# A graph attention layer: a group of masks and high products, and the mean's product, taken forward in the order of the engines

### What does this kernel compute?

```python
h = jnp.maximum(_layernorm(x, axis=-1), 0.0)
x = x + _L0_gnn_ref(h, adj, 1, W_gcn, W_att, a_att)

# in _L0_gnn_ref, c = 1:
logx = logmap0(x, c)
tmp = concat([0, logx[:, 1:] @ W_gcn])
h_in = logmap0(proj(expmap0(tmp, c), c), c)
h = h_in @ W_att                                # 4096 x 128
e = h @ a_att[:F_] + (h @ a_att[F_:]).T
att = softmax(where(adj > 0, e, MASK_FILL), axis=1)   # adj: 4096 x 4096
emb = proj(elu(att @ h), c)
out = expmap0(sigmoid(logmap0(emb, c)), c)
```

### What was edited?

Group 1's masks move on VectorE from behind squares(7) and corrections(0) to ahead of low(6), and the interleaved generator that had no steps there is dropped. On TensorE, high_part(1) moves from behind probes(6) to behind probes(5), ahead of transposes(6); the sums of the first batch move behind transposes(6); three idle products are added ahead of high_part(0); and mean_products(0) goes ahead of high_part(6). On ScalarE, mean_row(0) goes behind corrections(7).

```diff
@@ ScalarE
             mean_column(0)
             corrections(6)
+            corrections(7)
             mean_row(0)
-            corrections(7)
             squared_probes(0)
@@ VectorE
             run(centre(7), islice(second, 2))
+            run(masks_of(1))
             low(6)
             some(second, 1)
             low(7)
             some(second, 1)
             run(squares(7), islice(second, 2))
             corrections(0)
-            run(masks_of(1), islice(second, 0))
             some(second, 3)
@@ TensorE
             pe.matmul(pWsq, ones[:, :], wsq[:, :], start=True, stop=True).then_inc(wsq_made, 1)
+            idle_products(3)
             high_part(0)
+            probes(5)
+            high_part(1)
+            transposes(6)
             pe.wait_ge(c_split, 1)
             for n in range(SPLIT):
                 sum_of_all(n)
-            probes(5)
-            transposes(6)
             transposes(7)
             probes(6)
-            high_part(1)
             probes(7)
             low_part(0, 1)
@@ TensorE
             low_part(3, 4)
+            mean_products(0)
             high_part(6)
-            mean_products(0)
             low_part(4, 5)
```

### What did one profiled run look like?

How to read it: one execution, slowest core, us unless ns; L and a number is a source line. 1 busy time by engine, 2 the same in 40 slices (tenths; PEclk the granted TensorE clock), 3 DMA queues, 4 the chain that set the end, 5 groups by cost and what they waited for, 6 DMA issues and landing times.

```text
span 60.3 us, 1111 instructions; the slowest of 8 cores (59.2 to 60.3 us)
## 1 busy us (share of the span) xinstructions
PE 35.7 (59%) x298; PEld 20.6 (34%) x298; DVE 43.9 (73%) x208; ACT 42.8 (71%) x166; POOL 13.4 (22%) x37
## 2 busy tenths in 40 slices
PE   0000356958999475987999999999988800000000
PEld 0000345842725351784344474434427500000000
DVE  0039999799999999999999999961725794117600
ACT  2603889999999999999969899409314679995000
POOL 4300099900003100000032683007500000044000
PEclk9999999999999999955556999999999995555555
DMA  0897989999999999999999991000000000000330
GB/s 0 181 203 129 290 306 283 250 163 177 169 160 177 171 188 160 158 166 158 158 185 166 158 193 35 0 0 0 0 5 0 0 0 0 0 11 0 92 103 0
DMA packets 2889, 6.92 MB, mean 115 GB/s; under 512 B 320, under 2 KB 832, under 8 KB 2880
## 3 DMA queue, kind: packets, MB, share of 16 engines
q0 software_dynamic: 1152, 4.19, 43.0%
q1 hardware_dynamic: 1584, 2.49, 16.0%
q10 hardware_dynamic: 144, 0.13, 0.6%
HBM read 10.75 MB, written 0.26 MB: 183 GB/s over the span
## 4 chain that ended last, share of the span: by engine, by line
DVE 41%; PE 29%; ACT 15%; DMA 5%; issue 3%; DVEq 0%
PE bank L923 25%; DVE sb_z L514 9%; DVE sb_arena L533 7%; DMA sb_xs<-x 5%; DVE sb_pairs L508 5%; ACT sb_arena L297 3%; DVE sb_e L775 2%; ACT sb_decay L435 2%; DVE sb_arena L658 2%; ACT sb_decay L450 2%; ACT sb_arena L309 2%; ACT sb_zT L303 2%; DVE sb_res L815 1%; PE bank L929 1%; PE bank L1021 1%
## 5 line engine op out<-in xcount | busy, mean ns | idle before, releaser
L909 PE MATMUL bank<-sb_id,sb_arena 128*128 128x128 f16 x64 | 7.4, 292 | 8.2 <-DVE sb_arena L533 8.1
L336 ACT ACTIVATE sb_zlo<-sb_arena,sb_delta 128x128 f16<-128x128 f16 x32 | 9.9, 388 | 0.2 <-DVE sb_delta L652 0.2
L923 PE MATMUL bank<-sb_arena 128*128 128x512 f16 x32 | 9.3, 418 | 1.1 <-DVE sb_arena L658 1.1
L658 DVE TENSOR_SCALAR sb_arena<-sb_raw,sb_whi 128x512 f16<-128x512 bf16 x32 | 9.7, 337 | 0.0
L508 DVE BATCH_NORM_STATS2 sb_pairs<-sb_xs 128x6 f32<-128x256 f32 x16 | 6.3, 419 | 3.9 <-DMA sb_xs<-x 3.9
L909 PEld LDWEIGHTS bank<-sb_id,sb_arena 128*128 128x128 f16 x64 | 5.8, 133 | 9.7 <-issue 7.0
L923 PE MATMUL bank<-sb_arena,sb_zlo 128*128 128x512 f16 x32 | 8.6, 410 | 0.0
L309 ACT ACTIVATE sb_arena<-sb_z 128x127 f32<-128x127 f32 x28 | 8.2, 296 | 0.0
L303 ACT ACTIVATE sb_zT<-bank 128x1024 f16<-128x1024 f16 x8 | 8.0, 1005 | 0.0
L514 DVE TENSOR_SCALAR sb_z<-sb_xs,sb_pairs 128x128 f32<-128x128 f32 x32 | 7.8, 279 | 0.0
L297 ACT ACTIVATE sb_arena<-sb_z 128x512 f16<-128x512 f32 x8 | 5.0, 622 | 3.5 <-DVE sb_z L514 3.5
(11 more groups left out here) (136 smaller groups left out, 61.9 us busy)
## 6 DMA issues: line engine op xcount, KB each, us to landing
sb_raw<-adj POOLq DMA_DIRECT2D x8, 512.0 KB, 17.2
sb_xs<-x SPq DMA_DIRECT2D x7, 256.0 KB, 7.7
sb_w_all<-weights SPq DMA_DIRECT2D x1, 257.0 KB, 5.7
out<-sb_res SPq DMA_DIRECT2D x2, 128.0 KB, 2.6
sb_xs<-x ACTq DMA_DIRECT2D x1, 128.0 KB, 3.4
sb_xs<-x SPq DMA_DIRECT2D x1, 128.0 KB, 3.2
```

What stands on the lines that cost most here:

```text
L336: last = act.activation(zlo2[:, t, :], zhi[:, t, :], ACT.Copy, scale=delta[:, t:t + 1])
L658: dve.tensor_scalar(mask[:, t, :], raw[:, t, :], 0.0, whi[:, t:t + 1], ALU.is_gt, ALU.mult).then_inc(masks_ready, 1)
L909: last = pe.transpose(pZT[g % 2][:, n * P:(n + 1) * P], split[:, g * GT + k, half, :], id16[:, :])
L923: return pe.matmul(pAgg[:, :], features, edges, start=start, stop=stop)
```

### How fast was the old version?

| | |
|---|---|
| time, median of 3 runs | 62.3 us (62.13 to 62.32) |
| the profiled execution's own time | 62.46 us |
| span of its slowest core, shown in the profile (core 0) | 60.3 us |
| spans of the 8 cores | 59.2 to 60.3 us |
| mean granted TensorE clock of the 8 cores | 0.820 to 0.876 |
| TensorE busy, 298 matmuls | 35.7 us (59%) |
| VectorE busy, 208 instructions | 43.9 us (73%) |
| ScalarE busy, 166 instructions | 42.8 us (71%) |

### Faster or slower?

Slower: a run takes 1.8% more time than it did.

| | before | after |
|---|---|---|
| time, median of 5 runs | 62.3 us (62.1 to 62.54) | 63.4 us (62.94 to 64.36) |
| ratio to before, 95% interval | | 1.0176 [1.0137, 1.0215] |
| the profiled execution's own time | 62.46 us | 62.94 us |
| span of its slowest core | 60.3 us (core 0) | 60.8 us (core 5) |
| mean granted clock of the cores | 0.820 to 0.876 | 0.869 to 0.911 |

The change made the kernel 1.1 us slower. The profiled execution after is the fastest of its five, so its span understates the difference. Some executions are slow ones, in which one die's cores are longer at a lower clock, and this is such a one (die 1 at 60.7 us and 0.890, die 0 at 59.9 us and 0.909), so the ratio leaves it out.

A forecast was written before the change was run, and what follows sets the result against it. TensorE was taken to bound the kernel from 28.5 to 45.0 us. Second sums at 35.1 us against 34.9 gave no gain, and a clock drop costs 1 to 2 us; forecast 63.3 us, range 62.1 to 64.6, without a stated sum.

The forecast's parts named there:

- the two terms: Second sums at 35.1 us against 34.9 at full clock; some cores' clock dropping again near 30 us, costing 1 to 2 us.
- The hole of some 1.7 us ahead of probes(7): TensorE between probes(6) and probes(7): idles some 1.7 us, as the last copy of zT moves from 28.59 to 29.75–30.75 us.
- The second chain only 0.6 us late: VectorE, with its masks back later: second c, weights and correction(1) come only about 0.6 us late, at 34.2 us.
- At full clock the second sums about 0.2 us later, so no gain: TensorE: 30.8 + 4.0 + a 0.3 us wait gives second sums at 35.1 us, against 34.9; products end at 45.1.
- TensorE bounds the kernel from 28.5 us on: From 28.5 us to the neighbour products' end at 45.0 us, the chain of waits runs on TensorE.
- The clock drops again on some cores near 30 us, for 3 us or more, costing 1 to 2 us: TensorE at the new gap, with tiny and short products before it: half-clock products take 0.45 us for 0.21.
- The three idle products fill 0.93 us and may save the clock of the earlier drop: TensorE before 23.30 us: idle products fill 0.93 us and may save the clock that fell at about 25.7 us.
- The mean's product takes away a wait that nothing needs: ScalarE: moving the mean's product only removes a 2.22 us wait that nothing on the path needs.

### Why was the prediction right, and which of its terms were off?

The prediction said slower, 63.3 us with a range of 62.1 to 64.6, and 63.4 us was measured (ratio 1.0176, 1.0137 to 1.0215). **The main cause is the clock that falls behind a hole of 1.66 us on TensorE**: the four high products taken forward used to fill the time between probes(6) and probes(7), and nothing took their place. Behind it three of the eight cores ran some 3 us at half clock and started the second sums, which open the last long run of products, 0.7 to 1.0 us later than the other five; the program is as slow as its slowest core. With six idle products in that hole and nothing else changed, no core fell behind it, and the ratio went from 1.0176 to 1.0031. The rest, about 0.2 to 0.4 us, is VectorE's chain behind the early masks.

That 63.3 and 63.4 lie so close is partly luck: from 62.3 us the prediction's own terms, 0.2 us and 1 to 2 us, give 63.5 to 64.5 us, and how it came from there to 63.3 it does not say. Measured on the latest core of each, the two terms were 0.06 and 0.96 us.

- *The hole of some 1.7 us ahead of probes(7).* Right: 1.66 us on the slowest core, released by ScalarE's last copy of zT. The chain was as foretold: masks ahead of the squares, lengths 0.94 us later (1.0 was said), the copy with them.
- *The second chain only 0.6 us late.* Right in kind, too large: corrections(1) came 0.36 us later on every core (10.82 against 10.46 us after the first mask). ScalarE's logarithm (`lw`) had slack before: VectorE used it 0.5 us after it was there, with masks in between, and 0.1 us after it in the kernel with the change. So part of the delay was absorbed. With the masks early and TensorE's order as before the kernel took 62.9 us, 0.58% above the one before, and with the move undone altogether 62.67 us (1.0008): the masks alone, with the drop of the clock that goes with them, cost some 0.3 us (those two intervals overlap; the traces give 0.36 us on every core).
- *At full clock the second sums about 0.2 us later, so no gain.* Near. (The end of the products was put at 45.1 us; 35.1 and 10.1 make 45.2.) The five undisturbed cores started them at 12.17 us after the first mask. Against the core that was slowest before (12.11 us) that is 0.06 us; against the other cores of before (11.8 us) 0.36 us.
- *TensorE bounds the kernel from 28.5 us on.* This was read from the chain of one core, and is true of three at most. On the five others VectorE's corrections(1), which finish the low halves of group 1, released or just preceded the low products of group 1 (on three of them TensorE waited 0.33 us), and the second sums started 11.8 us after the first mask whatever the clock had been. Seven of the eight cores before spent over 6 us at half clock between 20 and 33 us, and it cost none of them over 0.3 us.
- *The clock drops again on some cores near 30 us, for 3 us or more, costing 1 to 2 us.* Right: three of eight, starting between 30.1 and 31.2 us, for some 3 us each. The size was a little high: 0.7 to 1.0 us. Some 3.4 us at half clock lose about 1.7 us of products. But on an undisturbed core the eight high products are followed by the low ones of group 1 after 2.45 us (31.71 to 34.16), and need 1.72 of them; so 0.7 us of the loss went into waiting that was there anyway. This is the term that decides the result.
- *The three idle products fill 0.93 us and may save the clock of the earlier drop.* They did on six of eight cores; the two others had fallen at about 21 us, ahead of them. Without them all eight fell at 22 to 25 us, and the ratio was 1.0253 (64.03 us). But with them and without the move, the kernel took 62.67 us against 62.63: that drop had cost hardly anything before.
- *The mean's product takes away a wait that nothing needs.* Right: ScalarE's wait fell from 2.22 to 0.82 us and the last corrections ended at 40.6 us, not 42.5; the stretch from the second sums to the first output product stayed at 10.48 us.

On the clock itself: where products of 512 columns follow each other, they start about 0.41 us apart at a granted clock of 0.50 (before the change, 1.65 us from the first of four at 28.52 us to the instruction behind them; the prediction had 0.45) and 0.215 us apart at 1.00 (1.72 us over eight):
```profile
35.73 1.89 PE L923 MATMUL bank<-sb_arena 128*128 128x512 f16 x8
37.45 1.89 PE L923 MATMUL bank<-sb_arena,sb_zlo 128*128 128x512 f16 x8
```
The Trainium skill, "TensorE: Matmul & The Clock Gate", section "Wait — 56ns, not 53.3ns?", gives 426.7 and 215.7 ns for them; the rows agree at full clock and within 4% at half. The same page, section "HAM oscillation — how this bites in real kernels", tells of bursts of products with a DMA wait between them, after which the next burst starts at half clock. Here, around a wait of 1.66 us for ScalarE, the clock fell on three of eight cores: on core 7 at 30.1 us, ahead of the next products at 30.51, and on cores 4 and 5 some 0.4 and 0.9 us into them.

### What carries over to other kernels?

Before you take work forward on TensorE, ask what it filled where it stood, and what the next instruction there waits for. A hole in front of a stretch of dense products can cost time in the products behind it, beyond the waiting itself, since the clock may fall there and little hides the loss (0.7 to 1.0 us here). Half clock ahead of a wait for another engine was nearly free (over 6 us of it cost at most 0.3 us). Read the floor from several cores: the chain of the slowest one shows only what bound that one.

### What did the runs show of the hardware?

- The granted clock falls at different moments on cores that run the same program: after the change it fell at about 21 us on cores 1 and 5, behind the hole on cores 4, 5 and 7, and at no time between 19 us and the end of the products on cores 0, 2, 3 and 6. Core 5 had both. The same gap, 1.66 us on core 3 and on core 5, brought no drop on one and a drop that cost 0.96 us on the other.
- Products that nobody reads worked as a remedy: with six of them, 1.46 us, in the hole all eight cores of the profiled execution were at full clock from 24 us to the end of the products, even though seven of the eight still waited 0.71 us ahead of the products taken forward; three, 0.8 us ahead of the first high products, went with a clock that held there on six of eight.
- With only the masks early, TensorE waited 1.21 us ahead of the transposes, and the clock fell on all eight cores between 25.6 and 28.7 us; with the move undone, and at most 0.16 us there, it fell on one in that stretch. That the gap is the reason is likely; it was not tested alone.
